# Chunk 0's first tiles read in blocks of 39 rows from two copies of x, and high parts multiplied on a wait of their own

**Profiler page.** How to read it: one execution, slowest core, us unless ns; L and a number is a source line. 1 busy time by engine, 2 the same in 40 slices (tenths; PEclk the granted TensorE clock), 3 DMA queues, 4 the chain that set the end, 5 groups by cost and what they waited for, 6 DMA issues and landing times.

```text
span 628.8 us, 7699 instructions
## 1 busy us (share of the span) xinstructions
PE 594.3 (95%) x2034; PEld 381.9 (61%) x2034; DVE 570.1 (91%) x542; ACT 341.6 (54%) x401; POOL 494.0 (79%) x310
## 2 busy tenths in 40 slices
PE   0469999999999999999999999999999999999997
PEld 0136575756667575757666575757666675757654
DVE  3189999999999999999999999999999999999641
ACT  2244565638375565637375566637374656647431
POOL 5637898989888898989898898989898898839160
PEclk9989999999999999999999999999999999999999
DMA  7584765535365646536364656546254656540000
GB/s 236 157 264 133 255 189 194 175 114 182 103 216 149 217 158 209 166 123 193 105 208 127 207 167 208 166 159 201 77 180 137 213 162 209 165 175 26 1 0 0
DMA packets 77865, 99.41 MB, mean 158 GB/s; under 512 B 28816, under 2 KB 32178, under 8 KB 77724
## 3 DMA queue, kind: packets, MB, share of 16 engines
q1 hardware_dynamic: 69724, 92.96, 45.4%
q10 hardware_dynamic: 3008, 5.03, 2.5%
q0 software_dynamic: 5120, 1.29, 1.8%
HBM read 97.96 MB, written 5.47 MB: 164 GB/s over the span
## 4 chain that ended last, share of the span: by engine, by line
PE 93%; DMA 3%; POOL 1%; issue 1%; ACT 0%; ACTq 0%; DVE 0%; SPq 0%; POOLq 0%; DVEq 0%
PE acc L798 89%; DMA x_tiles<-x_scratch 1%; DMA gathered_x<-table_dram,rows 1%; DMA x_scratch<-gathered_x 1%; PE acc L819 1%; PE h L819 1%; POOL gathered_x L444 0%; DVE z L518 0%; POOL z_lo L453 0%; DMA x_scratch<-x_scratch 0%; ACTq L746 0%; PE acc L827 0%; PE h L870 0%; PE h L813 0%; PE acc L813 0%
## 5 line engine op out<-in xcount | busy, mean ns | idle before, releaser
L453 POOL TENSOR_TENSOR z_lo<-z,z_hi 128x1024 fp32r<-128x1024 f32 x144 | 341.3, 2398 | 66.5 <-ACT z_hi L636 64.4
L518 DVE TENSOR_TENSOR z<-x_tiles,h 128x1024 f32<-128x1024 f32 (+2 forms) x288 | 325.5, 1185 | 31.7 <-DMA x_tiles<-x_scratch 14.3
L798 PE MATMUL acc<-z,w_raw 128*128 128x512 f32 (+1 forms) x544 | 243.4, 595 | 1.0 <-DVE z L518 1.0
L636 ACT ACTIVATE z_hi<-z 128x1024 fp32r<-128x1024 f32 x144 | 152.5, 1060 | 142.5 <-DVE z L518 133.6
L798 PE MATMUL acc<-z_hi,w_lo 128*128 128x512 f32 x480 | 209.5, 436 | 4.6 <-POOL z_lo L453 4.6
L444 POOL DMA_INDIRECT gathered_x<-table_dram,rows x160 | 151.9, 949 | 49.7 <-issue 48.4
L798 PE MATMUL acc<-z_lo,w_hi 128*128 128x512 f32 x480 | 190.2, 396 | 0.0
L798 PE MATMUL acc<-z_hi,w_hi 128*128 128x512 f32 x448 | 177.4, 396 | 0.0
L798 PEld LDWEIGHTS acc<-z,w_raw 128*128 128x128 f32 (+1 forms) x544 | 103.5, 191 | 114.7 <-issue 103.0
L518 DVE TENSOR_TENSOR z_psum<-x_tiles,h 128x1024 f32<-128x1024 f32 x96 | 117.4, 1223 | 0.5
L528 DVE TENSOR_TENSOR z_lo<-z_psum,z_hi 128x1024 fp32r<-128x1024 f32 x96 | 115.2, 1219 | 0.8 <-ACT z_hi L636 0.8
(11 more groups left out here) (60 smaller groups left out, 74.9 us busy)
## 6 DMA issues: line engine op xcount, KB each, us to landing
x_tiles<-x_scratch SPq DMA_DIRECT2D x80, 512.0 KB, 5.3
x_tiles<-x_scratch SPq DMA_DIRECT2D x32, 1024.0 KB, 5.3
x_tiles<-x_scratch SPq DMA_DIRECT2D x16, 256.0 KB, 7.0
x_tiles<-x_scratch SPq DMA_DIRECT2D x32, 128.0 KB, 6.2
x_same_in<-x_scratch SPq DMA_DIRECT2D x47, 78.0 KB
x_scratch<-x_scratch SPq DMA_DIRECT2D x15, 234.0 KB
gathered_x<-table_dram,rows POOLq DMA_INDIRECT x160, 2.4
x_tiles<-w_split_dram ACTq DMA_DIRECT2D x1, 1152.0 KB, 5.7
```

Of the source, the lines that this page charges most:

```text
L453: nc.gpsimd.tensor_tensor(z_lo[0:k, q, 0:n, :], z[0:k, s, 0:n, :], z_hi[0:k, q, 0:n, :].bitcast(F32), ALU.subtract)\
L518: nc.vector.tensor_tensor(to, in0, h.unsqueeze(1).broadcast_to([k, n, COLS]), ALU.mult).then_inc(z_ready, 1)
L636: nc.scalar.activation(z_hi[0:k, q, 0:n, :], of, ACT.Copy)\
L798: final = nc.tensor.matmul(acc[:, :], w, of, start=(first and t == j and u == 0), stop=(last and t == j + n - 1 and u == len(parts) - 1))
```

**Starting point.**

| what | value |
|---|---|
| median of 3 executions | 628.49 us |
| the profiled execution's own time | 630.62 us |
| its span in the trace | 628.8 us |
| TensorE (PE) busy | 594.3 us, 95% |
| VectorE (DVE) busy | 570.1 us, 91% |
| ScalarE (ACT) busy | 341.6 us, 54% |
| GpSimd (POOL) busy | 494.0 us, 79% |
| chain that ended last, by engine | PE 93%, DMA 3%, POOL 1%, issue 1% |
| TensorE's waits from 0 to 90 us | 24.1 us for x_scratch<-x_scratch, 4.6 for POOL's z_lo, 1.0 for DVE's z |

**Reference program.**

```python
# x: [512, 39, 16], gathered from 39 tables by ids; S = 128
h, outs = x, []
for i, S in enumerate([128, 128, 128]):
    Wr = Ws[i].reshape(39, h.shape[1], S)
    out = relu(einsum('bfd,bgd,fgs->bsd', x, h, Wr) + bs[i][None, :, None])
    h, direct = (out[:, :S // 2], out[:, S // 2:]) if i < 2 else (h, out)
    outs.append(direct)
z = concatenate(outs, axis=1).sum(-1)            # [512, 256]
t = concatenate([z, dense_ctx], axis=1)          # [512, 272]
t = maximum(t @ W_top1 + b_top1, 0)
t = maximum(t @ W_top2 + b_top2, 0)
y = t @ W_top3                                   # [512, 1]
```

**Patch.** For chunk 0, x is written to the first 39 rows of the scratch. Pieces 0 and 1 are repeated by a copy as before, the last two pieces are written a second time, into rows 39 to 77, out of SBUF. The first seven tiles are read as three blocks of 39 partitions from these two copies, two blocks by SyncE's queue and one by ScalarE's; partitions 117 to 127 follow by a load of their own (`ends_loaded`), and the further copies of pieces 2 and 3 are made behind the blocks. The order of ScalarE's DMAs is another: the bases are loaded by it, the weights to be split come ahead of the biases, the dense loads behind the first split, and w2 behind the blocks. TensorE waits for z_hi, multiplies all products with it, and then waits for z_lo. Its warm multiplications are 5 and 4 instead of 4 and 2, the first of them behind the last gather, and the waits for layer 2's weights are moved to the start of layer 2.

```diff
--- before.py
+++ after.py
@@ -61,6 +61,12 @@
 GATHERED = [(0, 4), (4, 7), (7, GATHERS - 1), (GATHERS - 1, GATHERS)]
 
 
+COPIED = 2
+DOUBLED_FROM = PER * GATHERED[COPIED][0]
+
+
 def gathered_in(g):
     return [g0 <= g < g1 for g0, g1 in GATHERED].index(True)
 
@@ -69,7 +75,7 @@
 GATHERS_AT = {14: GATHERS}
 RING = 7
 
-WARM_BEFORE, WARM_BETWEEN = 4, 2
+WARM_BEFORE, WARM_BETWEEN = 5, 4
 SPLIT_RING = 5
 
 LAG = 2
@@ -196,7 +202,7 @@
 
     with ctx:
         COPIES = 16 * 2
-        W_LOADS = 16 * 3
+        W_LOADS = 16 * 2
 
         x_scratch = nc.dram_tensor("x_scratch", [CHUNKS, X_ROWS, COLS], F32, kind="Internal")
 
@@ -273,11 +279,14 @@
+        written_twice = sem("written_twice")
+        ends_loaded = sem("ends_loaded")
+        w_split_loaded = {n: sem(f"w{n}_split_loaded") for n in (1, 2)}
@@ -322,18 +331,41 @@
 
             return i * of_mode(modes) + of_mode(modes, earlier(g, run) + [GROUPS[g]])
 
-        def repeated(n, f0, f1):
-
-            first, more = x_scratch[n, f0:f0 + 1, :], x_scratch[n, FIELDS + f0:FIELDS + f0 + 1, :]
-            src = bass.AP(first.tensor, first.offset, [[COLS, f1 - f0], [0, ROWS_COPIED], [1, COLS]])
+        def repeated(n, f0, f1, at=1):
+
+            first, more = x_scratch[n, f0:f0 + 1, :], x_scratch[n, FIELDS * at + f0:FIELDS * at + f0 + 1, :]
+            copies = ROWS_COPIED + 1 - at
+            src = bass.AP(first.tensor, first.offset, [[COLS, f1 - f0], [0, copies], [1, COLS]])
             dst = bass.AP(more.tensor, more.offset,
-                          [[COLS, f1 - f0], [FIELDS * COLS, ROWS_COPIED], [1, COLS]])
+                          [[COLS, f1 - f0], [FIELDS * COLS, copies], [1, COLS]])
             return dst, src
 
         def rest(n):
             whole = FIELDS * (1 + ROWS_COPIED)
             return x_scratch[n, whole:X_ROWS, :], x_scratch[n, 0:X_ROWS - whole, :]
 
+        def piece(c, p, at=0):
+
+            g0, g1 = GATHERED[p]
+            f0 = FIELDS * at + PER * g0
+            if g1 < GATHERS:
+                return (x_scratch[c.n, f0:f0 + PER * (g1 - g0), :].rearrange("(g f) (r d) -> (f r) g d", f=PER, d=DIM),
+                        gathered_x[:, c.parity, g0:g1, :])
+            return (x_scratch[c.n, f0:FIELDS * (at + 1), :].rearrange("f (r d) -> (f r) d", d=DIM),
+                    gathered_x[0:LAST, c.parity, g0, :])
+
+        def block_of_doubles(part, k):
+
+            t0, t1 = PARTS0[part]
+            first = x_scratch[0, SHIFT_OF[t0]:SHIFT_OF[t0] + 1, :]
+            return (x_tiles[FIELDS * k:FIELDS * (k + 1), t0:t1, :],
+                    bass.AP(first.tensor, first.offset, [[COLS, FIELDS], [BETWEEN * COLS, t1 - t0], [1, COLS]]))
+
+        def ends_of_doubles():
+            first = x_scratch[0, SHIFT_OF[0]:SHIFT_OF[0] + 1, :]
+            return (x_tiles[PAIR_ROWS:128, 0:TILES0, :],
+                    bass.AP(first.tensor, first.offset, [[COLS, 128 - PAIR_ROWS], [BETWEEN * COLS, TILES0], [1, COLS]]))
+
         def same_block(n, k):
             row = SAME_AT[k]
             return x_same_in[FIELDS * k:FIELDS * (k + 1), :], x_scratch[n, row:row + FIELDS, :]
@@ -346,13 +378,7 @@
 
                 for p, (g0, g1) in enumerate(GATHERED):
                     sp.wait_ge(x_gathered[p], c.n * (16 * (g1 - g0)) + 16 * (g1 - g0))
-                    if g1 < GATHERS:
-                        x_c = x_scratch[c.n, PER * g0:PER * g1, :].rearrange(
-                            "(g f) (r d) -> (f r) g d", f=PER, d=DIM)
-                        sp.dma_start(x_c, gathered_x[:, c.parity, g0:g1, :]).then_inc(scratch_written[p], 16)
-                    else:
-                        x_c = x_scratch[c.n, PER * g0:FIELDS, :].rearrange("f (r d) -> (f r) d", d=DIM)
-                        sp.dma_start(x_c, gathered_x[0:LAST, c.parity, g0, :]).then_inc(scratch_written[p], 16)
+                    sp.dma_start(*piece(c, p)).then_inc(scratch_written[p], 16)
 
             def copy_scratch(c, meanwhile=lambda: None):
 
@@ -376,6 +402,10 @@
                 at = BUFFER[c.parity]
                 for part, (t0, t1) in enumerate(PARTS0):
                     load_tiles(c, at + t0, SHIFT_OF[t0], t1 - t0, doubles_loaded[part])
+                load_last(c)
+
+            def load_last(c):
+                at = BUFFER[c.parity]
                 for half in (slice(0, HALF), slice(HALF, 128)):
                     sp.dma_start(x_tiles[half, at + LAST_TILE, :],
                                  x_scratch[c.n, LAST_SHIFT:LAST_SHIFT + HALF, :]).then_inc(last_loaded, 16)
@@ -386,17 +416,25 @@
                         load_tiles(c, at, shift, n, singles_loaded[p])
 
             sp.dma_start(ids_sb[:, :], ids).then_inc(ids_loaded, 16)
-            sp.dma_start(bases_sb[:, :], bases).then_inc(ids_loaded, 16)
             c0, c1 = Chunk(0), Chunk(1)
             write_scratch(c0)
-
-            sp.wait_ge(first_copied, 16 * (len(GATHERED) + 1))
-            for k in range(1, SHIFTS):
+            sp.dma_start(*piece(c0, len(GATHERED) - 1, at=1)).then_inc(written_twice, 16)
+
+            for p in range(COPIED, len(GATHERED)):
+                sp.wait_ge(scratch_written[p], 16)
+            sp.wait_ge(written_twice, 16 * (len(GATHERED) - COPIED))
+            sp.wait_ge(first_copied, 16 * (COPIED + 1))
+            for k in range(SHIFTS - 1):
                 sp.dma_start(*same_block(0, k)).then_inc(x_same_loaded, 16)
-            load_doubles(c0)
+            for part in range(len(PARTS0)):
+                for k in range(SHIFTS - 1):
+                    sp.dma_start(*block_of_doubles(part, k)).then_inc(doubles_loaded[part], 16)
+            load_last(c0)
+
+            sp.wait_ge(first_copied, 16 * (COPIED + 2))
             load_singles(c0, 0)
+            load_singles(c0, 1)
             write_scratch(c1)
-            load_singles(c0, 1)
             copy_scratch(c1, lambda: load_singles(c0, 2))
             sp.wait_ge(x_same_ready, 1)
             load_same(c1)
@@ -502,9 +540,11 @@
                         dve.wait_ge(x_same_ready, of.n + 1)
                     for part, (t0, _) in enumerate(PARTS0):
                         if j == t0:
-                            dve.wait_ge(doubles_loaded[part], of.n * 16 + 16)
+                            dve.wait_ge(doubles_loaded[part], of.n * 16 + 16 * SHIFTS)
                     at, h = BUFFER[of.parity] + j, x_same[0:k, :]
                 else:
+                    if layer == 1 and j == 0 and isinstance(i, int) and i == 0:
+                        dve.wait_ge(ends_loaded, 16)
                     if layer == 1 and j <= LAST_TILE < j + n:
                         dve.wait_ge(last_loaded, i * 32 + 32)
                     if layer == 1 and j in PIECE_AT:
@@ -713,7 +753,7 @@
                         finish0_direct(c.after(1))
 
             def split_high(layer):
-                act.wait_ge(w_loaded[layer], W_LOADS)
+                act.wait_ge(w_split_loaded[layer], 16)
                 for of, q, m in split_list:
                     if of == layer:
                         nc.scalar.activation(w_hi[:, q:q + m, :], to_split[:, q:q + m, :], ACT.Copy)\
@@ -722,6 +762,7 @@
                 for high_part, half in ((w_hi, slice(0, HALF)), (w_lo, slice(HALF, 128))):
                     nc.scalar.activation(high_part[half, q, :], to_split[half, q, :], ACT.Copy).then_inc(w_hi_ready, 1)
 
+            act.dma_start(bases_sb[:, :], bases).then_inc(ids_loaded, 16)
             act.wait_ge(ids_loaded, 32)
             act.dma_start(w_raw[0][:, :, :], w0).then_inc(w_loaded[0], 16)
             act.wait_ge(mirror_cleared, 1)
@@ -730,25 +771,38 @@
                 rows = slice(FIELDS * k, FIELDS * (k + 1))
                 act.dma_start(mirror[rows, t0:t1, :], w0_mirror[rows, t0:t1, :])\
                     .then_inc(mirror_loaded, 16)
+            act.dma_start(to_split[:, 0:SPLIT1, :], w_split[:, 0:SPLIT1, :]).then_inc(w_split_loaded[1], 16)
             for n, b in ((0, b0), (1, b1), (2, b2)):
                 act.dma_start(bias[n][:, :], b.rearrange("(p a) -> p a", a=1)).then_inc(w_loaded[n], 16)
-            for n, w, q0, q1 in ((1, w1, 0, SPLIT1), (2, w2, SPLIT1, len(SPLIT))):
-                act.dma_start(to_split[:, q0:q1, :], w_split[:, q0:q1, :]).then_inc(w_loaded[n], 16)
-                act.dma_start(w_raw[n][:, :, :], w).then_inc(w_loaded[n], 16)
+            act.dma_start(w_raw[1][:, :, :], w1).then_inc(w_loaded[1], 16)
+            act.dma_start(to_split[:, SPLIT1:len(SPLIT), :], w_split[:, SPLIT1:len(SPLIT), :])\
+                .then_inc(w_split_loaded[2], 16)
+
+            split_high(1)
             act.wait_ge(dense_cleared, 2)
             for at in DENSE_AT:
                 act.dma_start(dense_raw[at:at + DIM, :], dense).then_inc(dense_loaded, 16)
                 act.dma_start(wt1_raw[at:at + DIM, :], wt1[256:, :]).then_inc(dense_loaded, 16)
-
-            split_high(1)
-            for p, (g0, g1) in enumerate(GATHERED):
-                act.wait_ge(scratch_written[p], 16)
```

(59 more changed lines are left out.)

**Effect.** New time over old: 1.0068, so slower.

The changed kernel took 633.18 us (median of 6) against 629.16 for the kernel before beside it (median of 6): a ratio of 1.0068, 95% interval 1.0049 to 1.0087. It is slower, where 624.2 us was forecast. Measured again later (ten executions, beside 18 of the kernel before), the ratio was 1.0051 (1.0034 to 1.0069).

What follows compares the result with a forecast made beforehand. TensorE's unbroken 543.91 us of multiplications from 44.60 us was taken as the bound, so only an earlier or faster start gains: 2 us from loads plus 1.9 to 2.5 from TensorE, 4 to 4.5 in all, giving 624.2 us, range 620.8 to 626.6.

Steps and rivals of the forecast that it cites:

- The first loads can start 2 us earlier: Before chunk 0's first tiles: taking the last copies inside x_scratch (2.32 us) off the path starts loads 2 us earlier.
- Blocks of 39 rows land as fast as whole tiles: Load of chunk 0's first tiles, 8.36 us on the chain: cutting it into 39-row blocks was to cost nothing.
- TensorE's stream starts at the high part and at a kept clock; of these 5.3 us 1.9 to 2.5 remain: TensorE's stream: 2.38 us sooner plus some 2.9 from the clock, cut because VectorE's layer-0 products hold it until 59.4.
- The clock stays up: TensorE at 44 to 48 us: two extra warm multiplications fill idle time, lifting the 0.50 clock; some 2.9 us.
- a way to the other side: First tiles' load: badly spread 39-row blocks meeting w2's load double its 8.36 us, giving 632.6 us; chance of slower 0.04.

Runs made afterwards that it cites:

- TensorE's part alone: Kernel before with high products ahead of the low part's wait, warm multiplications 5 and 4 (first behind the last gather), later layer-2 weight waits; loads unchanged: 630.35 us, ratio 1.0005.

**Why the prediction was wrong.**

A gain of 4 to 4.5 us was forecast; the changed kernel is 3.2 to 4.3 us slower (ratios 1.0051 and 1.0068 in two measurements). **The main cause is the form of the loads of chunk 0's first tiles: blocks of 39 partitions.** With blocks of 32 partitions in their place, and with them no separate load of the last 11 partitions, the changed kernel's median fell from 633.46 to 631.52 us, ten executions of each in the same rounds, all ten with blocks of 32 below all ten with 39. That is about half of the loss. Two more losses were measured: tiles 16 to 19 of chunk 0 requested late, 1.3 to 2.4 us, and a warm-up of TensorE that ends too early, 2.3 us, seen in kernels without blocks. No run puts all three right at once. The steps of the prediction, one by one:

- *The first loads can start 2 us earlier.* Wrong: 23.61 us against 23.99, 0.4 us. In the kernel before, the last copy on this path was issued at 20.91 and landed at 23.99. What takes its place, the second write of piece 2, waits its turn in ScalarE's queue behind three copies that take 0.74, 0.60 and 0.87 us to issue; it goes out at 21.55, and the loads that wait for it are issued at 23.61. One DMA of some 2 us was put in place of another.
- *Blocks of 39 rows land as fast as whole tiles.* Wrong, and the costliest step. In 30 to 36 us the DMA engines were busy 1.01 of the time and moved 215 GB/s, against 1.06 and 303 before; the last product of layer 0 started at 39.27 and not at about 35.2. With the blocks in the kernel before (and TensorE's part of the change), where neither w2's load nor late copies run among them, the rate was 203 GB/s and the last two products started at 40.21; with blocks of 32 they started at 33.26, and with whole tiles on the same two queues at 33.53. The Trainium skill (DMA: Bandwidth & Descriptors, Why a DMA increments its semaphore by 16 and not by 1) says that a transfer uses the largest number of DMA engines up to 16 that divides the slowest dimension of both sides; by that rule 13 for 39 partitions, 16 for 32 or 128. The traces agree in direction; they don't show which engine carried a packet. The rule does not account for all of it: 13 sixteenths of 302 GB/s are 245, an estimate from that page's rule, and 203 were measured. In the traces each packet also took longer: in 26 to 36 us some 117 ns of busy DMA time with blocks of 39 (1297 packets, share 0.95) against 90 in the kernel before (1823 packets, share 1.02). Why is open.
- *TensorE's stream starts at the high part and at a kept clock; of these 5.3 us 1.9 to 2.5 remain.* Right in size, when the warm-up is placed well: with TensorE's part of the change alone (high parts multiplied ahead of the wait for the low part, more warm multiplications between the layers, later waits for layer 2's weights) and the first warm-up behind the copies as before, the kernel took 627.9 us, ratio 0.9968, 2.0 us faster.
- *The clock stays up.* Wrong where it counted. At 44 to 48 us it was 1.00, as forecast (0.50 before). But the change also starts the first warm-up at the last gather: it ran from 19.6 to 26.7, TensorE then idled 5.18 us, and the granted clock of 32 to 34 us was 0.50, the lower of its two levels (1.2 GHz). In TensorE's part alone this early warm-up cost 2.3 us (630.35 against 627.9 us; ratios 1.0005 and 0.9968), all that the part wins. The start time of the warm-up stood in the diff, and the prediction counted only the number of multiplications. In the changed kernel the low clock hides behind the late tiles: TensorE waited for VectorE again at 37.76 and 40.01 us. With blocks of 32 it shows: the 14 multiplications of layer 0 took 8.85 us there, against 6.17 with the late warm-up.
- *Nothing behind the first tiles is touched.* This was assumed and not said. Tiles 16 to 19 of chunk 0 are requested behind the write and the copy of chunk 1's x. The change puts one more load ahead of that write, and makes the loads ahead of it wait for the late copies, so the write begins at 35.14 us and not at 28.97; its last pieces wait for a gather of chunk 1 that took 8.50 us to land, and the last write took 5.01. SyncE requested the tiles at 48.12 us and not at 41.20, and VectorE waited 1.88 us for them. With these tiles requested ahead of the write the wait was gone and the kernel took 631.96 us, 1.3 to 2.4 us less by the ratios.

The prediction named a way to the other side, with 632.6 us and a chance of 0.04: blocks that spread badly over the DMA engines and meet w2's load, so that the load of the first tiles doubles. Slow blocks are what happened; how they spread over the engines is not shown. The price was right by luck, since it set a doubled load against a gain of 4.3 us elsewhere. The load did not double: from its first request to VectorE's last product it took 14.9 us in place of 10.4 (24.40 to 39.27, 24.78 to 35.2). And the gain did not come. Of w2's load, named with it, the runs show no clear share: put back ahead of the gathers it gave 632.94 us.

Roughly, in us against the kernel before: TensorE's part -2.0, its early warm-up +2.3, blocks of 39 some +2, late tiles 16 to 19 some +1.3 to 2.4, together 3.6 to 4.7. The parts overlap in time and were not all run together.

**What to carry to other kernels.**

The speed of a load can depend on how it is cut into partitions, not on its bytes alone: here blocks of 39 partitions moved 203 GB/s, blocks of 32 moved 261 and whole tiles 302. Before a load is cut into blocks, look at a row of the same form. A warm-up is worth what its end is worth: place it so that it runs into the products it warms for, and look in the diff at when it starts. And when requests are put in another order on a queue, follow the queue past the first tensor to the next one that an engine waits for.

**What the runs showed that was not expected.**

- At nearly the same share of busy time (1.04 to 1.07 in 30 to 36 us) the DMA engines moved 203 GB/s with blocks of 39 partitions, 261 with blocks of 32 and 302 with whole tiles on the same two queues. That 32 is in between points to a cost of narrow blocks besides the number 39; the runs don't say what it is, and the tiles came no later for it (last products from 33.26 us, against 33.53).
- TensorE's 14 multiplications of chunk 0's layer 0 took 6.17 us when they ran on from the warm-up, 7.97 us after 4.37 us of idle time and 9.37 us after 5.51, at a mean clock in 30 to 36 us of 1.00, 0.72 and 0.60. Between the last two, 0.8 us of delay in the first product became 2.2 at VectorE's first product of layer 1. The length of the idle time doesn't settle it alone: after 3.68 us the changed kernel with blocks of 32 took 8.85, at 0.56.
- Whole tiles on two queues, with no block at all, took 632.71 us, 2.6 above the same kernel on one queue by the ratios. The tiles came 0.5 us later; the rest is put down to the low clock, by the trace alone.
- The same changed kernel had its last first tile at 39.27 us in one profile and at 41.29 in another, with the loads issued at 23.61 and 24.72: what a profile of the start of a kernel shows varies by 1 to 2 us, so the medians decide.
